# A top-32 attention whose threshold comes from two lists of 32, with its end woven into the experts

### What is the reference?

```python
scores = einsum("bhqd,bhkd->bhqk", q, k) * HEAD_DIM ** -0.5      # 4 x 16 x 256 x 64
keep   = 32 largest of the 64 keys of each (b, h, q)             # ties: the earlier key
probs  = softmax(where(keep, scores, -inf))
out    = (probs @ v) @ Wo.T + bo
x      = x + out                                                 # then the experts of layer 0
```

### What was edited?

For each score row of 64 keys the smaller and the larger of the keys n and n + 32 are formed: the list of smaller ones and the list of (negated) larger ones, 32 numbers each. The 16 largest of each of the 32 lists (two MAX8 and one MATCH_REPLACE8) give the threshold, the 32nd largest score. GpSimd (VectorE for the last tile) compares the scores with it (`>=` and `>`, in bf16), TensorE transposes both masks and counts, by products with constant 0/1 matrices, who is taken among equal scores, ScalarE copies the transposed masks and exponentials out of PSUM, and VectorE applies the mask to the transposed exponentials. The products with the values write 32 rows each, in four groups of rows. The four column blocks of the first expert unit are placed between the steps of the last tile. In the attention of layers 1 and 2, masks, maxima and normalising go by pairs of score banks in place of single banks and fours. A DMA and two small copies load the counting matrices.

```diff
+    def dve_pairs(self, dve, i):
+        v.tensor_tensor(k.lst[:, 0:H0, :], scores[:, :, 0:self.PAIR], k.sc[:, i % TB, :, self.PAIR:N], ALU.min)
+        v.scalar_tensor_tensor(k.lst[:, H0:self.LISTS, :], scores[:, :, 0:self.PAIR], -1.0, k.nsc[:, :, :], ALU.mult, ALU.min)
-    def dve_tile(self, dve, b, tt):
-        for r in range(self.ROUNDS):                    # 4
-            for h in range(H0):                         # 16
-                v.max(top[:, h, :], src[:, tt, h, :])
-            for h in range(H0):
-                v.match_replace(k.w[:, tt, h, :], top[:, h, :], src[:, tt, h, :], imm_value=NEG)
+    def dve_lists(self, dve, i):
+        self.dve_pairs(dve, i)
+        v.tensor_reduce(k.nm[:, tt, :], k.lst[:, H0:self.LISTS, :], AX, ALU.min)
+        v.tensor_scalar(k.nb[:, tt, :], k.nm[:, tt, :], self.scale, None, ALU.mult)
+        for n in range(self.LISTS):                     # 32
+            v.max(k.top[:, n, 0:8], k.lst[:, n, :])
+        for n in range(self.LISTS):
+            v.match_replace(k.w[:, n, :], k.top[:, n, 0:8], k.lst[:, n, :], imm_value=NEG)
+        yield
+        for n in range(self.LISTS):
+            v.max(k.top[:, n, 8:16], k.w[:, n, :])
+        yield
+        v.scalar_tensor_tensor(k.least[:, :, :], k.top[:, H0:self.LISTS, :], -1.0, k.top[:, 0:H0, :], ALU.mult, ALU.max)
+        v.tensor_reduce(k.thr[:, tt, :], k.least[:, :, :], AX, ALU.min)
+    def dve_probsT(self, dve, i, g):
+        v.scalar_tensor_tensor(probT, self.four(self.SUMB), TOPK - N + 0.5, probT, ALU.is_le, ALU.mult)
-    def pool_probs(self, pool, b, tt):
-        gp.tensor_scalar(k.w[:, tt, :, :], k.w[:, tt, :, :], NEG / 2, None, ALU.is_lt)
-        gp.tensor_tensor(k.prob[:, tt, :, :], k.w[:, tt, :, :], k.ex[:, tt, :, :], ALU.mult)
+    def pool_compare(self, pool, i):
+        for g in range(2):
+            gp.tensor_tensor(k.over[:, :, :], k.sc[:, tt, hs, :], k.thr[...].to_broadcast([P, 8, N]), ALU.subtract)
+            for out, op in ((k.ge, ALU.is_ge), (k.gt, ALU.is_gt)):
+                gp.tensor_scalar(out[:, tt, hs, :], k.over[:, :, :], 0.0, None, op)
+    def pe_counts(self, pe, i, g):
+        matmul(k.ps[:, self.SUMB, :], k.count16[:, 0:P], k.geT[:, g, :], start=True, stop=False)
+        matmul(k.ps[:, self.SUMB, :], k.count16[:, P:2 * P], k.gtT[:, g, :], start=False, stop=True)
     def pe_pv(self, pe, b):
-        for j in range(8):
-            matmul(k.ps[:, 5, 0:S], k.vbd[:, j, :], k.probT[:, j, :], ...)
+        for at, w in ((0, k.vbd), (S, pair0)):
+            for j in (0, 2, 4, 6, 1, 3, 5, 7):
+                rows32 = slice(j // 2 * 32, j // 2 * 32 + 32)
+                matmul(k.ps[rows32, self.PVB, at:at + S], w[:, j, rows32], k.probT[:, j, :], ...)
...
# TensorE, the end of the first attention
+    a0.pe_compared(pe, last, 0)
+    a0.pe_exps(pe, last, 0)
+    f0.pe_up(pe, 0, (0,))
+    a0.pe_counts(pe, last, 0)
+    a0.pe_compared(pe, last, 1)
+    f0.pe_up(pe, 0, (1,))
+    a0.pe_exps(pe, last, 1)
+    a0.pe_counts(pe, last, 1)
+    rt.read(pe, 0, 0)
+    f0.pe_up(pe, 0, (2,))
+    a0.probs_ready(pe)
+    f0.pe_up(pe, 0, (3,))
+    a0.pe_pv(pe, B - 1)
...
# attention of layers 1 and 2
     def dve_maxes(self, dve, b, j):
-        for m in range(4):
-            v.tensor_reduce(k.anm[:, slot:slot + 1], k.ps[:, m, 0:self.KEYS], AX, ALU.max, negate=True)
+        for qt in range(TB):
+            banks = slice(2 * qt, 2 * qt + 2)
+            if self.layer == 2:
+                v.tensor_tensor(sc, sc, k.maskf[...].to_broadcast([P, 2, N]), ALU.add)
+            v.tensor_reduce(k.anm[:, slot:slot + 2], k.ps[:, banks, 0:self.KEYS], AX, ALU.max, negate=True)
     def dve_normal(self, dve, b, j):
-        dve.wait_ge(self.s_e, 4 * g + 4)
-        v.reciprocal(sums, sums)
+        for qt in range(TB):
+            dve.wait_ge(self.s_e, 4 * g + 2 * qt + 2)
+            v.reciprocal(k.asm[:, slot:slot + 2], k.asm[:, slot:slot + 2])
```

More of the change, by code:

```diff
@@ L456, in __init__ @@
         self.s_q, self.s_qe, self.s_sc, self.s_se = cs("q"), cs("q_out"), cs("scores"), cs("scores_out")
-        self.s_top, self.s_nb, self.s_e = cs("topk"), cs("negmax"), cs("exp")
-        self.s_m, self.s_p, self.s_t, self.s_te = cs("taken"), cs("probs"), cs("probsT"), cs("probsT_out")
+        self.s_lst, self.s_top, self.s_e = cs("lists"), cs("topk"), cs("exp")
+        self.s_cmp, self.s_pt, self.s_re, self.s_p = cs("compared"), cs("counts"), cs("compared_T_out"), cs("probsT")
+        self.s_ov = cs("over")
         self.s_pv, self.s_ct, self.s_o, self.s_oe = cs("pv"), cs("ctxT"), cs("out"), cs("out_copied")
@@ L464, in ready, with scores_read, probs_ready, group @@
         wait(e, self.s_x, t // TB + 1)
+    def scores_read(self, e):
+        e.wait_ge(self.s_se, 2 * self.TILES)
+    def probs_ready(self, e):
+        e.wait_ge(self.s_p, 2 * self.TILES)
+    def group(self, i, g):
+        return self.k.probT[:, 4 * g:4 * g + 4, i % TB * P:(i % TB + 1) * P]
+    def four(self, bank):
+        return self.k.ps[:, bank, :].rearrange("p (j q) -> p j q", q=P)
+    def scores(self):
+        return self.k.ps[:, self.SB:self.SB + 2, :].rearrange("p a (h n) -> p (a h) n", n=N)
     def pe_q(self, pe, b):
@@ L478, in pe_scores, with pe_compared @@
         for c in range(2):
-            mm = k.nc.tensor.matmul(k.ps[:, 1 + c, :], k.qT[:, tt * P:(tt + 1) * P],
+            mm = k.nc.tensor.matmul(k.ps[:, self.SB + c, :], k.qT[:, tt * P:(tt + 1) * P],
                                     k.kbd0[:, b, 8 * c:8 * c + 8, :], start=True, stop=True)
         mm.then_inc(self.s_sc, 1)
[L483 to L487, removed]
-            self.context.banks_free(pe)
-        for j in range(8):
-            mm = k.nc.tensor.transpose(k.ps[:, 3 + j // 4, (j % 4) * P:(j % 4 + 1) * P],
-                                       k.prob[:, tt, 2 * j:2 * j + 2, :], const(k, "ident"))
-        mm.then_inc(self.s_t, 1)
+    def pe_compared(self, pe, i, g):
+        k, n, tt = self.k, 2 * i + g, i % TB
+        wait(pe, self.s_cmp, 4 * i + 2 * g + 2)
+        wait(pe, self.s_re, 3 * n)
+        if n == 0:
+            self.context.banks_free(pe)
+            k.setup.ranks_ready(pe)
+            self.norm.ready(pe, N_A0 + 1)
+        elif g == 0:
+            wait(pe, self.s_oe, (i - 1) // TB)
+        for bank, a in ((self.GEB, k.ge), (self.GTB, k.gt)):
+            for j in range(4):
+                mm = k.nc.tensor.matmul(k.ps[:, bank, j * P:(j + 1) * P], a[:, tt, 8 * g + 2 * j:8 * g + 2 * j + 2, :], k.ident16[:, :],
+                                        start=True, stop=True)
+            mm.then_inc(self.s_pt, 1)
@@ new lines, in pe_exps @@
+    def pe_exps(self, pe, i, g):
+        k, n, tt = self.k, 2 * i + g, i % TB
+        wait(pe, self.s_e, i + 1)
+        wait(pe, self.s_re, 3 * n)
+        for j in range(4):
+            mm = k.nc.tensor.transpose(k.ps[:, self.EXB, j * P:(j + 1) * P], k.ex[:, tt, 8 * g + 2 * j:8 * g + 2 * j + 2, :], const(k, "ident"))
+        mm.then_inc(self.s_pt, 1)
+    def pe_counts(self, pe, i, g):
+        k, n = self.k, 2 * i + g
+        wait(pe, self.s_re, 3 * n + 2)
+        wait(pe, self.s_p, n)
+        k.nc.tensor.matmul(k.ps[:, self.SUMB, :], k.count16[:, 0:P], k.geT[:, g, :], start=True, stop=False)
+        k.nc.tensor.matmul(k.ps[:, self.SUMB, :], k.count16[:, P:2 * P], k.gtT[:, g, :], start=False, stop=True).then_inc(self.s_pt, 1)
@@ L494, in pe_pv @@
     def pe_pv(self, pe, b):
         k = self.k
-        wait(pe, self.s_te, 2 * b + 2)
+        wait(pe, self.s_p, 2 * TB * (b + 1))
         wait(pe, self.s_vb, b + 1)
         wait(pe, self.s_ct, b)
[L499 to L503, removed]
+        for at, w in ((0, k.vbd), (S, const(k, "pair0").rearrange("p (j d) -> p j d", j=8))):
+            for j in (0, 2, 4, 6, 1, 3, 5, 7):
+                rows32 = slice(j // 2 * 32, j // 2 * 32 + 32)
+                mm = k.nc.tensor.matmul(k.ps[rows32, self.PVB, at:at + S], w[:, j, rows32], k.probT[:, j, :],
+                                        start=(j % 2 == 0), stop=(j % 2 == 1))
@@ L529, in act_exps @@
[L529 to L533, removed]
+        wait(act, self.s_sc, i + 1)
+        wait(act, self.s_cmp, 4 * (i - 1))
+        scores = self.scores()
+        k.nc.scalar.activation(k.sc[:, i % TB, :, :], scores, ACT.Copy).then_inc(self.s_se, 1)
+        wait(act, self.s_lst, 2 * i)
+        k.nc.scalar.activation(k.nsc[:, :, :], scores[:, :, self.PAIR:N], ACT.Copy, scale=-1.0).then_inc(self.s_se, 1)
@@ L539, in act_probsT, with act_compared @@
[L539 to L544, removed]
+        a.then_inc(self.s_e, 1)
+    def act_compared(self, act, i, g):
+        k, n = self.k, 2 * i + g
+        act.wait_ge(self.s_pt, 4 * n + 1)
+        k.nc.scalar.activation(k.geT[:, g, :], k.ps[:, self.GEB, :], ACT.Copy).then_inc(self.s_re, 1)
+        act.wait_ge(self.s_pt, 4 * n + 2)
+        k.nc.scalar.activation(k.gtT[:, g, :], k.ps[:, self.GTB, :], ACT.Copy).then_inc(self.s_re, 1)
```

(250 more changed lines are left out.)

163 lines of the change are left out of this document (88 added, 75 removed).

### What did one profiled run look like?

One profiled execution on the slowest core, in us unless ns is written; L12 is line 12 of the kernel. 1 busy time (PEld: TensorE's weight loads), 2 busy tenths in 40 slices (PEclk: granted clock), 3 DMA queues, 4 the chain that ended last, 5 costly groups with the idle time before them and its releaser, 6 DMA issues.

```text
span 1176.2 us, 16901 instructions
## 1 busy us (share of the span) xinstructions
PE 962.3 (82%) x5734; PEld 730.8 (62%) x5734; DVE 713.8 (61%) x3080; ACT 463.2 (39%) x1131; POOL 220.4 (19%) x223
## 2 busy tenths in 40 slices
PE   3244534799999988888999698979899899987998
PEld 1132423599966556874646365567789688865797
DVE  3999999532166664237675866678751767246434
ACT  2223223244346545546575455624042134231321
POOL 3242425023200001211000400050331310110211
PEclk9556656799999998999999899989999899986999
DMA  7000000022200004853000000000111000000693
GB/s 275 3 2 0 1 1 1 1 72 91 99 1 1 1 1 142 259 169 148 2 1 1 1 1 1 1 1 1 53 55 54 18 19 1 18 27 1 226 333 122
DMA packets 30197, 64.87 MB, mean 55 GB/s; under 512 B 2712, under 2 KB 18848, under 8 KB 29216
## 3 DMA queue, kind: packets, MB, share of 16 engines
q1 hardware_dynamic: 28064, 59.56, 14.8%
q0 software_dynamic: 1024, 2.10, 0.5%
q10 hardware_dynamic: 1024, 2.14, 0.5%
HBM read 58.02 MB, written 5.77 MB: 54 GB/s over the span
## 4 chain that ended last, share of the span: by engine, by line
PE 55%; DVE 14%; ACT 7%; issue 2%; DMA 2%; POOL 2%; SPq 0%; ACTq 0%; DVEq 0%
PE ps L780 15%; ACT a_probs L1478 5%; PE ps L840 5%; PE ps L1898 4%; PE ps L1435 4%; PE ps L1254 3%; DVE a_probs L1545 3%; PE ps L1095 3%; PE ps L1390 2%; PE ps L1405 2%; PE ps L1353 2%; PE ps L1451 2%; PE ps L1421 2%; PE ps L1370 2%; DVE a_negmax L1528 1%
## 5 line engine op out<-in xcount | busy, mean ns | idle before, releaser
L1478 ACT ACTIVATE a_probs<-ps,a_negmax 128x320 f32<-128x320 f32 x192 | 98.5, 525 | 94.4 <-DVE a_negmax L1528 94.4
L1528 DVE TENSOR_REDUCE a_negmax<-ps 128x1 f32<-128x320 f32 x192 | 80.7, 482 | 20.4 <-PE ps L1405 19.3
L1435 PE MATMUL ps<-a_probsT,a_v 128*64 128x256 f32 (+1 forms) x576 | 81.3, 400 | 4.9 <-ACT a_oT L1494 4.6
L1405 PE MATMUL ps<-a_k,a_q 64*128 64x320 f32 x384 | 71.3, 477 | 14.7 <-ACT a_probs L1478 14.3
L1421 PE MATMUL ps<-consts_sb,a_probs 128*128 128x128 f32 x384 | 70.9, 286 | 12.9 <-DVE a_probs L1545 7.4
L1910 ACT ACTIVATE f_h<-ps,vecs_sb 128x512 f32<-128x512 f32 x64 | 44.1, 689 | 90.9 <-PE ps L780 90.6
L569 DVE MATCH_REPLACE8 a_w<-a_top,a_w 128x64 f32<-128x64 f32 x384 | 74.9, 208 | 0.0
L490 PE MATMUL ps<-consts_sb,a_prob 128*128 128x128 f32 x64 | 14.8, 409 | 69.0 <-POOL a_prob L616 42.4
L1421 PEld LDWEIGHTS ps<-consts_sb,a_probs 128*128 128x128 f32 x384 | 47.6, 146 | 35.6 <-ACT a_probsT L1486 22.0
L1545 DVE TENSOR_SCALAR a_probs<-a_probs,a_sums 128x320 f32<-128x320 f32 x192 | 68.7, 421 | 1.7
L2015 DVE SCALAR_TENSOR_TENSOR x_res<-ps,r_comb,x_res 128x128 f32<-128x128 f32 x64 | 18.0, 344 | 74.3 <-PE ps L1898 74.3
(11 more groups left out here) (283 smaller groups left out, 2385.4 us busy)
## 6 DMA issues: line engine op xcount, KB each, us to landing
wf_sb<-wf_dram SPq DMA_DIRECT2D x24, 512.0 KB, 3.5
ws_sb<-wf_dram SPq DMA_DIRECT2D x16, 768.0 KB, 6.1
ws_sb<-wf_dram SPq DMA_DIRECT2D x22, 514.0 KB, 5.4
ws_sb<-ws_dram SPq DMA_DIRECT2D x4, 1024.0 KB, 5.8
wa_sb<-wf_dram SPq DMA_DIRECT2D x5, 768.0 KB, 6.0
routed_y<-wf_sb SPq DMA_DIRECT2D x8, 256.0 KB, 5.8
ws_sb<-ws_dram SPq DMA_DIRECT2D x4, 512.0 KB, 6.0
routed_x<-f_w_high SPq DMA_DIRECT2D x2, 704.0 KB, 11.7
```

Source lines behind the costliest of these rows:

```text
L1405: k.nc.tensor.matmul(k.ps[:, m, 0:self.KEYS], k.aq[64 * hh:64 * hh + 64, j, qt * P:(qt + 1) * P], k.ak[64 * hh:64 * hh + 64, j, :], start= ...
L1435: mm = k.nc.tensor.matmul(k.ps[64 * hh:64 * hh + 64, 7, 0:S], k.av[0:r, c, h * 64:(h + 1) * 64], k.apt[0:r, j % 2, hh, c, :], start=(c == ...
L1478: k.nc.scalar.activation(k.ap[:, slot, :], k.ps[:, m, 0:self.KEYS], ACT.Exp, bias=k.anm[:, slot:slot + 1], scale=1.0, accum_out=k.asm[:, s ...
L1528: v.tensor_reduce(k.anm[:, slot:slot + 1], k.ps[:, m, 0:self.KEYS], AX, ALU.max, negate=True).then_inc(self.s_mx, 1)
```

### What were the times without the change?

| what | value |
| --- | --- |
| median of three runs | 1179.99 us (1176.1 to 1180.37) |
| profiled execution: its time / its span | 1177.98 / 1176.2 us |
| busy over the span: PE, DVE, ACT, POOL | 962.3, 713.8, 463.2, 220.4 us |
| 40 to 80 us: DVE, PE, ACT, POOL busy, granted PE clock | 39.52, 11.34, 13.58, 18.86 of 40 us, 0.59 |
| 80 to 120 us: the same | 39.55, 20.20, 11.72, 10.37 of 40 us, 0.63 |
| 180 to 210 us: the same | 29.64, 10.64, 11.27, 15.63 of 30 us, 0.63 |
| 240 to 300 us (experts): the same | 16.13, 60.00, 25.63, 19.14 of 60 us, 1.00 |
| 340 to 360 us (layer 1 attention): the same | 16.00, 18.50, 12.88, 1.88 of 20 us, 1.00 |
| 580 to 620 us (layer 2 attention): the same | 26.23, 37.55, 24.91, 0.58 of 40 us, 1.00 |

### What did the forecast say?

Until about 210 us VectorE was taken to bound the kernel. The sum was 1180 - 33 (tiles) + 5 (waiting) - 8 (end of the first attention) - 5 (pairs in layers 1 and 2) = 1139 us, range 1112 to 1162.

### Did it help?

Faster: a run takes 3.5% less time than it did.

| | before | after |
| --- | --- | --- |
| median of four runs | 1178.41 us | 1136.87 us |
| ratio, 95% interval | | 0.9645 (0.9621 to 0.967) |
| profiled execution: time / span | 1177.98 / 1176.2 us | 1134.9 / 1133.1 us |
| busy: PE, DVE, ACT, POOL | 962.3, 713.8, 463.2, 220.4 us | 960.8, 675.6, 486.2, 239.0 us |

The kernel is 41.5 us (3.5%) faster. The chain of waits gives marks that both kernels pass; first start us, then length us. An expert unit is an up product (the first matrix of an expert) and a down product (the second). Here the kernel before: what VectorE does right after the search for the kept keys, the start of the first expert unit, the second unit's up product, the first down product, the last output products of the attentions of layers 1 and 2.

A forecast was written before the change was run, and what follows sets the result against it.

The forecast's parts named there:

- the search for the kept keys: First attention, eight tiles: 33 us less VectorE work, with 5 us of waiting for the counts given back.
- the end of the stage: End of first attention: products and sums overlap in row groups, a first expert unit is hidden; 8 us less after give-backs.
- the pairs in layers 1 and 2: Attention of layers 1 and 2: going by pairs saves 5 us; TensorE is already over 90% busy there.
- The tile: First attention, VectorE: about 17 us per tile after 21.1, 4 less per tile, 33 over eight tiles.
- 5 us of waiting in all: First attention: VectorE waits some time for the counts, 5 us in all.
- MAX8 (3.1 us for 32) and replacements (5.2): VectorE lists of 32 fewer numbers: 100 ns per MAX8, 160 per replacement; 64 MAX8 6.4 us, 32 replacements 5.1 per tile.
- the small steps and the operations on 512 numbers: VectorE, per tile: pair operations, reduction and maskings of 512 numbers about 0.68 us each; small steps and waits about 1.9.
- VectorE stays the bound: First attention: GpSimd's passes, about 7.9 us a tile, and ScalarE's copies fit beside VectorE's 17 us.
- its way to a slower kernel: Each tile's masking waits about 11 us for GpSimd, transposes, copies: 28 against 21 per tile, 1222 us; chance of slower 0.04.
- The products in row groups: End of first attention: products with the values and sums, 10.0 us on the chain, overlap in four groups, taking 3 to 4.

### Why was the prediction right in time, and where its steps missed?

The forecast was 1139 us (1112 to 1162); measured were 1136.87. The direction and its mechanism, less work of VectorE for each tile, held. Three terms of the sum were off: the search for the kept keys won 9 us more than forecast, the end of the stage gave 4 less and the pairs in layers 1 and 2 about 3 less. That they nearly cancelled is luck.

- **The main cause.** In the first attention VectorE's work per tile fell from 21.45 us (four rounds of 16 MAX8 and 16 replacements over 64 numbers) to 15.55 us (64 MAX8 and 32 replacements over 32 numbers, and the operations around them). Eight tiles at 5.9 us are 47; 9.9 us of new waits for the counts take some of that back. The search ended at 174.8 us in place of 211.9, 37 of the 43.1 us between the two profiled spans. With 41.2 us of replacements put back on VectorE the kernel took 1166.09 us, 29.2 more, the rest of them filling its waits. The gain also needs the products in row groups, as said below.
- **The tile, mis-sized.** The forecast had 17 us per tile after 21.1, and 5 us of waiting in all, 28 us won. Measured: 15.55 after 21.45, 9.9 us of waiting, 37 us won. The 21.1 took one interval of 5.28 us, the last of a tile, for every round; the other three take 5.4. MAX8 (3.1 us for 32) and replacements (5.2) were about as estimated (3.2 and 5.1); the small steps and the operations on 512 numbers, which overlap and start 0.60 to 0.72 us apart, were put too high.
- **"VectorE stays the bound": only in part.** GpSimd's passes do fit beside a tile (8.1 us), as the forecast said. But the path of comparing, transposing, copying and counting, with the next scores made in between, takes 15.3 us, and VectorE's steps up to the next threshold another 1.5, 16.9 in all beside 15.55 of work: in five of the eight tiles VectorE waited for the counts. With the replacements left out, the kernel took 1129.39 us, 7.5 less (4.3 of it in the search, by the traces), where 41 us of VectorE work went away, and two of its tiles were still 16.87 us long. The forecast had this path as its way to a slower kernel, at 11 us behind each tile's work; it was longer than that, but it runs beside the next tile's lists and not behind them.
- **The products in row groups.** The forecast counted them once, at the end, from 10.0 to 3 or 4 us. They took 1.9 us there. Part of that is the clock: before, the first 16 products took 6.57 us at a granted clock of 0.56, most of it at the lower level (1.2 GHz), after TensorE had been busy 1.97 of the 4.37 us ahead of them; after, all 32 ran at 1.00 (2.4 GHz), after it had been busy 9.64 of 11.41 us. Over all rows at 1.00 the last set took 6.9 us, so of the 8.1 us won about 5.0 are the row groups and 3.1 the clock. What the forecast missed is that GpSimd needs the products done before it can spread the next values and compare: with the products over all rows the kernel took 1157.66 us, 20.8 more, 15.0 of them before the end of the last threshold. In the kernel before, the same row groups alone gave 1175.96 us, 3.7 less, which its interval doesn't tell from none. So some 17 of the 41.5 us come only with the lists and the row groups together.
- **The end, mis-sized.** Forecast 8 us; measured 3.8 (from the end of the search to the first down product 21.6 us before, 17.8 after). The products gave 8.1 us, and the up products of the first expert unit, woven into the last tile, 2.8 (from their end to the first down product 7.2 us before, 4.4 after). But from the search to the products it is now 11.4 us (174.81 to 186.22) where it was 4.4 (211.89 to 216.26): the last tile's comparing, copying and counting stand in that gap, behind router steps on VectorE and a table load on ScalarE (1.28 us), 7.0 us given back.
- **The pairs in layers 1 and 2, mis-sized.** Forecast 5 us for taking maxima, masks and normalising by pairs of score banks; undoing them alone cost 1.6 us, within the intervals. By the traces layer 1 became 2 us longer with them, which stays unexplained, and layer 2's attention 4.4 us shorter; its groups went from 4.63 to 4.45 us where TensorE now ends each step, so there was little to win.

Of the row groups the Trainium skill, "TensorEngine Tiling (Array Packing)", section Theoretical Speedup, says that weights of at most 32 columns can gain up to 4 times. The trace agrees: 32 instructions of 256 columns in 1.93 us are 0.060 us each, against 0.216 in one block (16 in 3.45 us), 3.6 times, both at a granted clock of 1.00.

### What carries over to other kernels?

When the bounding engine is relieved, follow its results round the other engines once, back to the next step that needs them, and compare that path with the new length: here it was 16.9 us beside 15.55, so the next 41 us of VectorE work were worth only 7.5. A part that counts once in the old order can count in many tiles in the new one: the products' row groups were worth about 4 us alone (not clear of noise) and 21 us together with the lists. A forecast that meets the time can still have its terms wrong; marks along the chain of both traces show which. Before the price of a product is taken from a row, its granted clock belongs beside it: here most of the first half of the old products ran at 1.2 GHz.

### What did the runs show of the hardware?

On VectorE, MAX8 over 64 numbers came every 0.133 us (16 in 2.13) and over 32 every 0.096 (32 in 3.07); a replacement with its load every 0.197 us over 64 (16 in 3.15) and every 0.161 over 32 (32 in 5.15). Halving the list saves 28% of a MAX8 and 18% of a replacement, not half. Worked out from these, of the 9.8 us that the lists save per tile 6.3 come from making 32 replacements fewer and 3.5 from shorter lists; about 4 go to the operations around them.

Not expected was what a small step of VectorE met when it scaled 16 numbers per row beside GpSimd (timeline of the kernel after):

```profile
154.72 2.34 POOL L685 TENSOR_TENSOR a_vbd<-v,consts_sb 128x1024 f32<-128x1024 f32 x1 [10.62 <-PE ps L567]
155.12 1.97 DVE L641 TENSOR_SCALAR a_nb<-a_negmax 128x16 f32<-128x16 f32 x1
```

It takes 0.17 us where it runs free, and 1.97 here: it ends at 157.09, GpSimd's instruction at 157.06. In five of the eight tiles it ended so, within 0.1 us of the GpSimd instruction beside it, between 0.59 and 1.97 us long; only the two long ones (1.54 and 1.97) also held up the MAX8 behind them. In one tile (44.96 us) it took 0.17 us while GpSimd was at work, which stays unexplained. The Trainium skill, "SBUF — State Buffer", section SBUF: two separate sides, says that VectorE and GpSimd share a pair of ports, and that when VectorE's instruction is in a two-port mode, or reads two inputs from SBUF while GpSimd reads SBUF too, whichever starts first holds the pair for its whole instruction and the other blocks. Five of the six tiles with GpSimd at work agree; no row shows the mode of the instruction.
